# Expert tiles of a vision tower with mixture of experts: one power instruction for two tiles, and another order of VectorE in a tile

## What was changed

GpSimd's power is issued in every second body, for columns of two tiles, and stands ahead of that body's scatter-add. The mean, variance and reciprocal root tiles grow from two columns to four. VectorE makes the variance of tile k-3 right behind the aggregate, ahead of the copy and bias add of tile k, which move behind it; the last step of tile k-4 comes last and waits for the power of its pair.

```diff
--- before.py
+++ after.py
@@ -323,7 +323,7 @@
         hbT = bd[:, :, :].rearrange("p (a q) n -> p a q n", a=2)
         idf = sb("idf", [128, NR])
         idx = sb("idx", [128, NR], int32)
-        st_m, mv_m, ve_m, rs_m = (sb("st_m", [128, 6]), sb("mv_m", [128, 2, 2]), sb("ve_m", [128, 2]), sb("rs_m", [128, 2]))
+        st_m, mv_m, ve_m, rs_m = (sb("st_m", [128, 6]), sb("mv_m", [128, NR, 2]), sb("ve_m", [128, NR]), sb("rs_m", [128, NR]))
 
         s_iota = sem("routing_constants")
         s_rc = sem("tile_table_chain")
@@ -518,6 +518,10 @@
             pool.wait_ge(s_pads, 16 * (E + 4))
 
             def body(k, j, q):
+                if q % 2 == 0 and tile(k, 3):
+                    t, a = k - 3, q // 2
+                    upto(pool, s_mc, 3, t)
+                    nc.gpsimd.tensor_tensor(rs_m[:, 2 * a:2 * a + 2], ve_m[:, 2 * a:2 * a + 2], mhalf[:, 0:2], ALU.pow).then_inc(s_mr, 1)
                 if tile(k, 5):
                     t, d = k - 5, (q + 3) % NR
                     upto(pool, s_z, 1, t)
@@ -525,10 +529,6 @@
                     pool_pause(G + t)
                     pool.indirect_dma_start(h_dram, bass.IndirectOffsetOnAxis(ap=idx[:, d:d + 1], axis=0),
                                             zb[:, d, :], None, compute_op=ALU.add).then_inc(s_zadd[d], 16)
-                if tile(k, 3):
-                    t, a = k - 3, (q + 1) % 2
-                    upto(pool, s_mc, 3, t)
-                    nc.gpsimd.tensor_tensor(rs_m[:, a:a + 1], ve_m[:, a:a + 1], mhalf[:, 0:1], ALU.pow).then_inc(s_mr, 1)
 
             tile_bodies(pool, body)
 
@@ -666,27 +666,27 @@
                     v.tensor_copy(idx[:, d:d + 1], idf[:, d:d + 1]).then_inc(s_ix, 1)
                 if tile(k, 0):
                     dve.wait_ge(s_xt[q], (j + 1) * 16)
-                    v.tensor_copy(idf[:, q:q + 1], xt[:, q, D:D + 1])
-                    v.tensor_tensor(xb[:, q, :], xt[:, q, 0:D], b2_bc[:, bass.ds(ea, 1), :].rearrange("p o n -> p (o n)"),
-                                    ALU.add).then_inc(s_xb, 1)
                 if tile(k, 3):
                     upto(dve, s_rz, 1, t)
                     v.bn_stats(st_m[:, :], zb[:, d, :]).then_inc(s_mc, 1)
                 if z:
-                    v.scalar_tensor_tensor(zb[:, q, :], zb[:, q, :], mv_m[:, a, 0:1], g2_bc[:, :], ALU.subtract, ALU.mult)\
+                    v.scalar_tensor_tensor(zb[:, q, :], zb[:, q, :], mv_m[:, q, 0:1], g2_bc[:, :], ALU.subtract, ALU.mult)\
                         .then_inc(s_mn, 1)
                 if tile(k, 3):
                     upto(dve, s_mc, 3, t, 1)
                     v.memset(pause[:, 0:1], 0.0)
-                    v.bn_aggr(mv_m[:, o_, :], st_m[:, :]).then_inc(s_mc, 1)
+                    v.bn_aggr(mv_m[:, d, :], st_m[:, :]).then_inc(s_mc, 1)
+                    upto(dve, s_mc, 3, t, 2)
+                    v.tensor_scalar(ve_m[:, d:d + 1], mv_m[:, d, 1:2], EPS, None, ALU.add).then_inc(s_mc, 1)
+                if tile(k, 0):
+                    v.tensor_copy(idf[:, q:q + 1], xt[:, q, D:D + 1])
+                    v.tensor_tensor(xb[:, q, :], xt[:, q, 0:D], b2_bc[:, bass.ds(ea, 1), :].rearrange("p o n -> p (o n)"),
+                                    ALU.add).then_inc(s_xb, 1)
                 if z:
-                    upto(dve, s_mr, 1, k - 4)
+                    upto(dve, s_mr, 1, k // 2 - 2 if isinstance(k, int) else j * 2 + q // 2 - 2)
                     upto(dve, s_mn, 1, k - 4)
-                    v.scalar_tensor_tensor(zb[:, q, :], zb[:, q, :], rs_m[:, a:a + 1], beta2_bc[:, :], ALU.mult, ALU.add)\
+                    v.scalar_tensor_tensor(zb[:, q, :], zb[:, q, :], rs_m[:, q:q + 1], beta2_bc[:, :], ALU.mult, ALU.add)\
                         .then_inc(s_z, 1)
-                if tile(k, 3):
-                    upto(dve, s_mc, 3, t, 2)
-                    v.tensor_scalar(ve_m[:, o_:o_ + 1], mv_m[:, o_, 1:2], EPS, None, ALU.add).then_inc(s_mc, 1)
 
             tile_bodies(dve, body)
```

## The program it belongs to

```python
x = _layernorm(x + sa, g1, beta1)
t = x.reshape(-1, D)                                  # D = 128
idx = jnp.argmax(t @ Wg + bg, axis=-1)                # one of E = 8 experts
h = jax.nn.gelu(jnp.einsum('td,edh->teh', t, W1) + b1, approximate=False)
y = jnp.einsum('teh,ehd->ted', h, W2) + b2            # only expert idx counts
moe = jnp.einsum('ted,te->td', y, onehot(idx))
return _layernorm(x + moe, g2, beta2)                 # (v - mean) * rsqrt(var + 1e-5) * g2 + beta2
# and the caller adds this to h
```

## The kernel as it stood

| what | value |
|---|---|
| time, median of 3 runs | 1012.65 us (1010.28 to 1020.99) |
| the profiled execution | 1017.64 us, its span 1015.9 us |
| busy over the span: TensorE, VectorE, ScalarE, GpSimd | 878.4, 668.8, 502.8, 408.2 us |
| 926 to 986 us, GpSimd busy | 18.04 of each 20 us |
| 966 to 986 us, TensorE, VectorE, ScalarE busy | 17.39, 12.89, 15.30 of 20 us |
| TensorE's granted clock, 906 to 986 us | 1.00 |
| granted clock in five of the stretches of 20 us from 720 to 880 us | 0.50, 0.63, 0.52, 0.67, 0.59 |
| 915 to 985 us, VectorE at L665 waits for the scatter-add's DMA | 21.4 us in 27 waits |
| the same stretch, VectorE at L685 waits for GpSimd's power | 3.1 us in 9 waits |
| power of 128x1 (L531) that started at 905.71 us | 0.56 us |
| power of 65x4 (L801), mean of 32 | 1203 ns |
| start of the products (L557) of successive tiles from 903.95 us | 903.95, 905.85, 907.74, 909.64 |

### Profiler output for the unedited kernel

How to read it: one execution, slowest core, us unless ns; L and a number is a source line. 1 busy time by engine, 2 the same in 40 slices (tenths; PEclk the granted TensorE clock), 3 DMA queues, 4 the chain that set the end, 5 groups by cost and what they waited for, 6 DMA issues and landing times.

```text
span 1015.9 us, 19986 instructions
## 1 busy us (share of the span) xinstructions
PE 878.4 (86%) x6474; PEld 748.1 (74%) x6475; DVE 668.8 (66%) x2334; ACT 502.8 (49%) x1059; POOL 408.2 (40%) x495
## 2 busy tenths in 40 slices
PE   2489888999999999999999999999898888478881
PEld 1377777878887888878788887878787766468770
DVE  7255565595969687786969687775745555446662
ACT  1235455565565555565565556443343232068770
POOL 7011011132334435352524434252433444448995
PEclk9679899999999998999999999997675765579996
DMA  8675244133140404133140400000000140024434
GB/s 183 156 172 121 47 95 101 39 64 78 25 99 10 107 2 106 34 75 66 42 96 12 106 2 12 1 13 1 12 1 11 46 158 5 15 60 54 54 47 102
DMA packets 75762, 61.66 MB, mean 61 GB/s; under 512 B 8120, under 2 KB 72348, under 8 KB 75484
## 3 DMA queue, kind: packets, MB, share of 16 engines
q1 hardware_dynamic: 64684, 54.58, 23.1%
q0 software_dynamic: 7808, 4.83, 3.7%
q10 hardware_dynamic: 3184, 1.14, 0.6%
HBM read 51.45 MB, written 11.75 MB: 62 GB/s over the span
## 4 chain that ended last, share of the span: by engine, by line
PE 44%; issue 17%; POOL 16%; DVE 16%; SPq 3%; ACT 2%; DMA 1%; POOLq 0%; DVEq 0%; ACTq 0%
PE ps_t L898 8%; PE ps_a L942 4%; POOL rows_by_expert L856 4%; PE ps_e L929 4%; PE ps_s L909 3%; DVE x_ring L1402 3%; POOL rs_m L531 3%; PE ps_a L1056 3%; PE ps_a L1038 3%; PE ps_a L973 3%; POOL km L809 2%; POOL rs_f L801 2%; PE ps_e L918 2%; PE ps_f L966 2%; POOL h_rows L526 2%
## 5 line engine op out<-in xcount | busy, mean ns | idle before, releaser
L898 PE MATMUL ps_t<-xd,w_tok 124*128 124x256 f32 x672 | 210.0, 434 | 19.5 <-DVE xd L1575 19.5
L898 PEld LDWEIGHTS ps_t<-xd,w_tok 124*128 124x128 f32 x672 | 126.7, 203 | 44.3 <-issue 20.2
L1189 ACT ACTIVATE eT<-ps_e 65x260 f32<-65x260 f32 x128 | 49.1, 383 | 186.7 <-PE ps_e L918 185.1
L1189 ACT ACTIVATE xd<-arena 28x896 f32<-28x896 f32 x96 | 106.5, 1115 | 30.2 <-DMA arena<-in_x 28.4
L1530 DVE RECIPROCAL rcx<-ps_e 65x4 f32<-65x4 f32 x128 | 22.4, 175 | 140.9 <-PE ps_e L929 140.2
L809 POOL TENSOR_TENSOR km<-kT,head_mask 128x260 f32<-128x260 f32 x128 | 79.6, 631 | 81.7 <-PE ps_s L909 81.4
L801 POOL TENSOR_TENSOR rs_f<-ve_f,mhalf 65x4 f32<-65x4 f32 x32 | 38.5, 1203 | 172.5 <-DVE ve_f L1392 172.5
L918 PEld LDWEIGHTS ps_e<-ident,e 65*65 65x65 f32 x512 | 54.9, 160 | 59.8 <-issue 51.0
L929 PE MATMUL ps_e<-va,eT 65*65 65x17 f32 x1024 | 90.2, 223 | 7.8 <-ACT eT L1189 7.6
L909 PE MATMUL ps_s<-km,qT 128*65 128x260 f32 x256 | 94.7, 456 | 2.4 <-POOL km L809 1.3
L929 PEld LDWEIGHTS ps_e<-va,eT 65*65 65x65 f32 x1024 | 83.0, 157 | 16.2 <-ACT eT L1189 11.8
(11 more groups left out here) (244 smaller groups left out, 1989.1 us busy)
## 6 DMA issues: line engine op xcount, KB each, us to landing
arena<-in_x SPq DMA_DIRECT2D x192, 196.0 KB
osb<-rows_by_expert SPq DMA_DIRECT2D x40, 66.0 KB, 1.9
h_rows<-h SPq DMA_DIRECT2D x16, 130.0 KB
out<-h_rows SPq DMA_DIRECT2D x1, 2080.0 KB, 8.3
arena<-in_L_ffn_W SPq DMA_DIRECT2D x1, 2048.0 KB, 8.4
arena<-in_L_tok_W SPq DMA_DIRECT2D x1, 1176.0 KB, 5.7
h_rows<-hT_all SPq DMA_DIRECT2D x2, 512.0 KB
rows_by_expert<-ts,pos_i POOLq DMA_INDIRECT x64, 2.2
```

The lines of the kernel that those rows point to most:

```text
L898: mm = nc.tensor.matmul(ps_t[:, 0:GI * NPP], w_tok[0:KP, s, :], xd[0:KP, :, s, :], start=(s == 0), stop=(s == STEPS - 1))
L1189: nc.scalar.activation(dst, src, ACT.Copy).then_inc(s, 1)
```

## Measured

New time over old: 1.0154, so slower.

The kernel after the change took 1030.01 us (median; 1023.88 to 1050.79), the kernel before, beside it, 1015.84 us (1008.78 to 1033.12). The ratio is 1.0154, with a 95% interval of 1.0112 to 1.0197: slower by 1.1 to 2.0%. Medians and ranges are over all executions, and the ratios leave out those that are over 1.5% longer than the fastest of the same kernel.

What follows compares the result with a forecast made beforehand. A loop through the ring of four row buffers was taken to bound the last stage: about 15 us over 19 pairs, +2, -1, +1.5 less the power saved, written as near +15; forecast 1028 us, range 1017 to 1042.

Steps and rivals of the forecast that it cites:

- GpSimd is full before: Last stage, 40 expert tiles: GpSimd's scatter-adds start every 2.46 us per tile, 1.93 without a power between them.
- The size of the loop: Last stage: power, scatter-add, landing, add, variance, next power take 5.7 us per pair, 2.85 per tile instead of 2.46.
- 2 us more until the first power: Start of the last stage: the first power waits one tile more, +2 us.
- the ring doesn't bind the first pair: Start of the last stage: the ring of four row buffers does not hold up the first pair, -1 us.
- the 1 us that I had: End of the last stage: the last two scatter-adds trail, +1.5 us, less the power saved.
- near 15: Sum over the last stage: about 15 us over 19 pairs, with start and end terms, written as near +15.
- TensorE's clock: Last stage: TensorE is less busy and its clock dips where it has gaps; 1 us allowed.
- The other side: Last stage: landing hidden, only the saved powers count, ending near 1006 us; faster by over 1% had chance 0.08.

## Afterwards

### Why the prediction was right

I forecast 1028 us, in a range of 1017 to 1042, and slower; measured were 1030.01 us, 1.5% above before.

**The main cause.** The change makes GpSimd issue the power ahead of a scatter-add, and the next power needs that very scatter-add to have landed. Row buffers form a ring of four, so VectorE's add of tile 2n+3 waits for the scatter-add of tile 2n-1 to land; the power of the next pair waits for that tile's variance; and 2n-1 was held behind the power before. In the trace after, the means over 15 pairs are: power to scatter-add 1.14 us, scatter-add to the add that its landing frees 3.44, add to the end of the variance 1.22, variance to the next power 0.10, in sum 5.90 us for two tiles. Before, GpSimd's own work set the pace with 4.99 us for two. So the last stage, from VectorE's first add of a tile to the start of the last scatter-add, took 120.2 us instead of 101.8. Two experiments show it. With eight row buffers instead of four and all else as in the change, the last stage took 97.7 us instead of 120.2. And in the kernel before, with only the placement changed (each tile's power ahead of the scatter-add, no pairs), it took 122.8 us instead of 101.8, and the kernel was 2.9% slower.

**GpSimd is full before, and a power costs it 0.53 us.** I took this from the distance of scatter-adds with and without a power between them. It held: without one they started 1.90 us apart after the change, where I had 1.93. The power for two columns took 0.79 us by its mean, 0.76 was estimated. What the pair saves on GpSimd it turned into waiting: it stood idle ahead of the power for 1.3 us per pair.

**The size of the loop.** I had 5.7 us for a pair: 1.07 to the scatter-add, 3.35 for the landing, 1.2 for the variance, 0.1 for semaphores. The terms measured 1.14, 3.44, 1.22 and 0.10, the first three each slightly more. Between the 7th and the 37th scatter-add, 15 pairs, the stage grew by 13.6 us; by my terms (5.7 against 4.92 us for two tiles) it would have been 11.7.

**The start, the end, and the sum.** Here the terms were poor. I had 2 us more until the first power, and the first scatter-add came only 0.4 us later than before, counted from the first add. I took 1 us off because the ring doesn't bind the first pair; but the second pair's lap took 7.38 us, as one landing took 4.85 us instead of some 3.4, and up to the 7th scatter-add the stage lost another 3.1 us. The last three added 1.2 us, near the 1 us that I had. My terms also add up to about 17 us and not to the "near 15" that I wrote. The stage grew by 18.4 us, so the terms come closer than the sum did. The whole kernel grew by 1.1 to 2.0%, some 11 to 20 us (14.2 by the medians), and cannot tell 15 from 18. So the loop was forecast, and that 1028 came within 2 us of the measured median is in part luck.

The Trainium skill's page "DMA: Bandwidth & Descriptors", section "Anatomy of one DMA — SWDGE (gpsimd) path", puts a GpSimd DMA at about 2.0 us plus its bytes over 436 GB/s, most of it the wait for the receipt of the write. For 64 KB that would be an estimated 2.15 us; the trace has 3.44 from the start of the scatter-add to the add behind its landing, so the measurement decides here. Of that, the instruction's own record is 1.55 to 1.6 us.

**TensorE's clock.** I allowed 1 us for dips, and dips came: 0.91 in three stretches of 20 us where it had been 1.00. They left no clear mark: the last three laps that began in the stretch with the clock at 1.00 took 5.89, 5.84 and 5.89 us, and those that began in the ones at 0.91 took 5.80 to 6.06. VectorE waited for landings and for the power there, and for no product. In the kernel with only the placement changed, two tiles took 6.13 us at a clock of 1.00 and 6.07 at 0.91.

**The other side.** The way to a faster kernel that I named, the landing hidden so that only the saved powers count, would have ended near 1006 us. With eight row buffers it is hidden, and the last stage was 4.1 us shorter than before in its one trace, where I had put the saving at 6; the whole kernel showed no difference (ratio 1.0044, 0.998 to 1.0108). So the pair may be worth some 4 us in that stage, if the ring is deep enough, but no gain in the whole time is shown.

**VectorE's new order.** Alone, with a power for each tile behind the scatter-add, the last stage was 1.8 us longer (ratio of the whole time 1.0037, 1.0001 to 1.0072). I had no term for that.

### What to carry to other kernels

When an engine's instruction order changes, follow each result around the buffer ring once: count what lies between the send that frees a buffer and the next instruction of the sender that needs this buffer's contents. Here the changed order with a ring of four made the last stage 22.5 us longer than the same order with a ring of eight, while GpSimd had less to do than before the change (401.4 us busy in the whole kernel, 408.2 before). A batched instruction also delays its first member and stops for its last: put other ready work between it and the first consumer, and deepen the ring before batching. With the pair's power moved behind the scatter-add of its body, so that no such work stood there, GpSimd took 1.19 us per pair from the end of the power to the next scatter-add, and the last stage took 109.3 us where 101.8 was the time without pairs.

### What the hardware showed beyond that

A scatter-add on GpSimd took up to 0.16 us longer when a VectorE instruction with two inputs in SBUF was in flight at its start. The timelines of VectorE and GpSimd in the kernel with VectorE's new order alone (a power for each tile, behind the scatter-add), two tiles:

```profile
930.30 0.35 DVE L688 SCALAR_TENSOR_TENSOR osb<-osb,rs_m,beta_bc 128x128 f32<-128x128 f32 x1
...
935.44 0.34 DVE L688 SCALAR_TENSOR_TENSOR osb<-osb,rs_m,beta_bc 128x128 f32<-128x128 f32 x1
```

```profile
930.49 1.61 POOL L526 DMA_INDIRECT h_rows<-osb,idx  x1 [0.24 <-issue]
...
935.55 1.70 POOL L526 DMA_INDIRECT h_rows<-osb,idx  x1 [0.24 <-issue]
```

At 930.49 VectorE's last step (two inputs in SBUF) had 0.16 us to run, and the scatter-add took 1.61; at 935.55 it had 0.23 left, and it took 1.70. With 0.20, 0.21 and 0.25 left it took 1.66, 1.66 and 1.71. Where no such instruction was in flight, as for the second scatter-add of a pair after the change, it took 1.55. This is no full rule. At 912.21 and 943.28 in the same trace VectorE's instruction had only just started (0.07 us before), with 0.32 left, and the scatter-add took 1.59; and in the kernel with only the placement changed it took 1.59 in most tiles with no such instruction in flight.

The Trainium skill's page "SBUF — State Buffer", section "Who interferes with whom", says that a VectorE instruction with two SBUF inputs contends with a GpSimd instruction that reads SBUF, over a port pair that one of them holds for its whole instruction. The same section reports a probe in which such a two-input instruction (tensor_tensor) did not stall a DMA. The durations above from 0.16 to 0.25 us left agree with a wait of that kind, the ones at 0.32 do not, and no run here isolates the port: the cause stays open.

The landing was mostly steady: from the start of a scatter-add to the add that it frees it took 3.30 to 3.58 us in 15 pairs after the change, whether the clock of TensorE was at 1.00 or 0.91. The one before them was slower, 4.85 us (scatter-add at 904.86, add at 909.71), at a clock of 1.00; no run shows why:

```profile
904.86 1.61 POOL L530 DMA_INDIRECT h_rows<-osb,idx  x1 [0.17 <-POOL pool_pause_out L513]
...
909.71 0.29 DVE L665 TENSOR_TENSOR osb<-osb,ps_f 128x128 f32<-128x128 f32 x1 [3.08 <-DMA h_rows<-osb,idx]
```
